# The per-tile phase of a cross-attention and mixture-of-experts kernel: mask, maxima, norms and instruction orders rewritten

**Profile.** One profiled execution on the slowest core, in us unless ns is written; L12 is line 12 of the kernel. 1 busy time (PEld: TensorE's weight loads), 2 busy tenths in 40 slices (PEclk: granted clock), 3 DMA queues, 4 the chain that ended last, 5 costly groups with the idle time before them and its releaser, 6 DMA issues.

```text
span 626.8 us, 13733 instructions
## 1 busy us (share of the span) xinstructions
PE 537.5 (86%) x3197; PEld 458.7 (73%) x3198; DVE 372.9 (59%) x925; ACT 265.8 (42%) x523; POOL 299.5 (48%) x464
## 2 busy tenths in 40 slices
PE   2579998898897840599999999599999999999993
PEld 1367887777785720488888888588788888888883
DVE  1936798998998448556534436644744643347441
ACT  1145665555555223445423325723623633236230
POOL 5354666776777454633544433254355254442222
PEclk9769999999999555699999999899999999999998
DMA  7810000000000014741111155326016011260000
GB/s 217 231 81 1 26 27 18 26 25 17 25 25 27 18 34 109 230 142 35 53 35 50 42 177 184 120 79 213 25 50 228 29 55 37 70 215 25 20 23 24
DMA packets 25603, 48.04 MB, mean 77 GB/s; under 512 B 10560, under 2 KB 18652, under 8 KB 25440
## 3 DMA queue, kind: packets, MB, share of 16 engines
q1 hardware_dynamic: 15552, 33.54, 17.1%
q0 software_dynamic: 7360, 13.19, 6.9%
q10 hardware_dynamic: 2656, 0.91, 0.7%
HBM read 39.30 MB, written 9.38 MB: 78 GB/s over the span
## 4 chain that ended last, share of the span: by engine, by line
PE 49%; DMA 6%; issue 4%; DVE 1%; POOL 0%; ACT 0%; SPq 0%; POOLq 0%; DVEq 0%; ACTq 0%
PE psum L1189 15%; PE psum L1190 14%; PE psum L1191 14%; PE psum L1219 4%; DMA split_w<-in_experts 4%; PE psum L1228 1%; DMA blk<-lists 0%; DMA rows<-z_rows,gather_at 0%; DMA so_far<-out_x,add_at 0%; DVE split_w L989 0%; DMA lists<-pair,pos 0%; ACT split_w L686 0%; DVE o_sb L1004 0%; POOL out_x L587 0%; ACT xnT L710 0%
## 5 line engine op out<-in xcount | busy, mean ns | idle before, releaser
L1189 PE MATMUL psum<-split_w,tb_hi 128*128 x288 | 117.7, 409 | 7.2 <-issue 5.3
L1190 PE MATMUL psum<-split_w,tb_hi 128*128 x288 | 113.6, 395 | 0.0
L1191 PE MATMUL psum<-split_w,tb_lo 128*128 x288 | 113.5, 394 | 0.0
L587 POOL DMA_INDIRECT out_x<-o_sb,add_at x36 | 36.8, 1023 | 134.5 <-DVE o_sb L1004 132.6
L1189 PE MATMUL psum<-split_w,aT_hi 128*128 x288 | 85.1, 295 | 7.0 <-DVE aT_lo L1012 6.9
L1012 DVE TENSOR_TENSOR aT_lo<-psum,aT_hi 128x512 fp32r<-128x512 f32 x72 | 46.3, 684 | 66.1 <-ACT aT_hi L701 65.5
L1190 PE MATMUL psum<-split_w,aT_hi 128*128 x288 | 82.2, 285 | 0.0
L1191 PE MATMUL psum<-split_w,aT_lo 128*128 x288 | 82.0, 285 | 0.0
L989 DVE TENSOR_TENSOR split_w<-split_w (+1 forms) x48 | 55.9, 1221 | 33.1 <-ACT split_w L686 30.9
L1189 PEld LDWEIGHTS psum<-split_w,tb_hi 128*128 128x128 f32 x288 | 54.8, 190 | 18.9 <-issue 9.2
L1191 PEld LDWEIGHTS psum<-split_w,tb_lo 128*128 128x128 f32 x288 | 54.7, 190 | 11.7
(11 more groups left out here) (164 smaller groups left out, 1055.9 us busy)
## 6 DMA issues: line engine op xcount, KB each, us to landing
split_w<-in_experts SPq DMA_DIRECT2D x28, 768.0 KB
split_w<-in_experts SPq DMA_DIRECT2D x1, 3072.0 KB
x_sb<-in_x SPq DMA_DIRECT2D x8, 256.0 KB, 5.7
z_rows<-rows SPq DMA_DIRECT2D x16, 128.0 KB
out_x<-x_sb SPq DMA_DIRECT2D x16, 128.0 KB
ceil_f<-in_mask ACTq DMA_DIRECT2D x2, 308.0 KB, 12.0
blk<-lists POOLq DMA_DIRECT2D x36, 1.0 KB
rows<-z_rows,gather_at POOLq DMA_INDIRECT x36
```

The source lines that it names most:

```text
L587: nc.gpsimd.indirect_dma_start(out_rows, bass.IndirectOffsetOnAxis(ap=add_at[:, c.par, :], axis=0), y[:, c.par, :], None, bounds_check=TOK ...
L1189: nc.tensor.matmul(dst, hi, w_hi, start=first, stop=False)
L1190: nc.tensor.matmul(dst, hi, w_lo, start=False, stop=False)
L1191: return nc.tensor.matmul(dst, lo, w_hi, start=False, stop=last)
```

**Timings so far.**

| what | value |
|---|---|
| median of three runs | 627.03 us |
| the profiled execution: time, span | 628.44 us, 626.8 us |
| mean granted TensorE clock | 0.927 of full speed |
| busy, share of the span: PE, weight loads, DVE, ACT, POOL | 86%, 73%, 59%, 42%, 48% |
| the chain that ended last: PE, DMA | 49%, 6% of the span |
| first score matmul of phase 1 | 25.25 us |
| last issue of a list write of phase 1 | 240.44 us |
| first expert matmul of phase 2 | 257.42 us |

**Reference program.**

```python
x = x + xattn(layernorm(x), ctx, ctx, mask, ...)       # 16 heads, scores/4, where(mask == 0, -1e9, scores), softmax, @ Wo.T + bo
x = x + ffn(layernorm(x), ...)

def ffn(x, ...):
    h = x + layer_norm(x, ln1_g, ln1_b) @ attn_w.T      # so x is normalized twice in a row
    t = layer_norm(h, ln2_g, ln2_b)
    top_vals, top_idx = top_k(t @ gate_w.T, 2)
    rw = softmax(top_vals)
    out = sum over e of comb[:, e] * ((silu(t @ gate[e].T) * (t @ up[e].T)) @ down[e].T)
    return h + out
```

**Modification.** Phase 1 is rewritten on all four engines; phase 2 is left alone. The mask becomes a bf16 tile of 0 or -1e30 that TensorE adds into the scores' banks by a product with a bf16 identity. The scores are computed in four strips of 32 rows, each in a bank of its own, with two heads of a strip told apart by zeros (`k_pair`); the heads are reordered by permuting columns of Wv, bv and rows of Wo on the host. VectorE takes the maxima and subtracts them straight from PSUM, in two parts of two banks. The second of the two norms in a row takes its scale from the first's variance: one power with two exponents' bases in place of a set of statistics of its own. The query product moves from QK to XT, the sum `x1` and its statistics from LN2 to PROJ, `h` from MIX to LN2, the router's `max` and `max_index` from LIST to MIX; each engine's order is new, and the transposed weights use banks 0 to 2 of the scores.

```diff
-BANK_HEADS = 512 // KEYS
+ROW_GROUPS, PAIR = 4, 2
+STRIP = P // ROW_GROUPS
+BANK_HEADS = KD * PAIR
@@ gpsimd: two column roots for norm 1, none for norm 2; no subtraction; before and tokens taken over
-            def inverse_root(norm, t, used=None):
+            def root(norm, t, used=None, used_count=0):
...
+                if norm == 1:
+                    width, steps_ = 2, 2
+                    nc.gpsimd.tensor_scalar(var_eps[norm][:, par, 1:2], mv[norm][:, par, 1:2], 1.0 + EPS, EPS * EPS, ALU.mult, ALU.add).then_inc(eps[norm], 1)
...
-                        nc.gpsimd.tensor_tensor(s3[:, h0:h1, :], s3[:, h0:h1, :],
-                                                s_max[:, par, h0:h1].unsqueeze(2).to_broadcast([P, h1 - h0, KEYS]),
-                                                ALU.subtract).then_inc(sub_done, 1)
+                    nc.gpsimd.tensor_tensor(before[:, 1 - par, :], before[:, par, :], chosen[:, par, :], ALU.add).then_inc(before_done, 1)
+                    nc.gpsimd.tensor_copy(pair[:, par, :, 0], of(tokens, t7)).then_inc(tok_done, 1)
+                if within(t4, TILES):
+                    root(1, t4, xf_done, number(t4) - 1)
+                if within(t5, TILES):
+                    root(3, t5, z2_done, number(t5) - 1)
+                if within(t0, TILES):
+                    root(0, t0, xn_done, number(t0) - 1)
@@ scalar: z goes to VectorE, e_sum comes; order xn, e2, e_sum, oT, xnT, uT, exp 0, qT, exp 1, tT, pT x3
-                if within(t5, TILES):
-                    norm_apply(2, z[:, t5[1], :], xf[:, t5[1], :], t5, z_done)
+                    nc.scalar.activation(e2[:, t7[1], :], top[:, t7[1], 0:1], ACT.Exp, bias=top[:, t7[1], 1:2], scale=-1.0).then_inc(e2_done, 1)
+                    nc.scalar.activation(e_sum[:, t7[1], :], e2[:, t7[1], :], ACT.Copy, bias=1.0).then_inc(esum_done, 1)
@@ vector, per tile: order o_rec, z, o_sb, top_f, x statistics, hot, chosen, scores, x1, place, h, picked, ..., xf, max, z2, max_index, shift
+                    nc.vector.reduce_max(s_max[:, t2[1], h0:h1].rearrange("p (g s) -> p g s", g=PART_BANKS), bank_pair(part), AX_X).then_inc(max_done, 1)
...
+                    dve.wait_ge(max_done, 2 * number(t2) + part + 1)
+                    nc.vector.tensor_tensor(
+                        s_sb[:, t2[1], h0 * KEYS:h1 * KEYS].rearrange("p (g s k) -> p g s k", g=PART_BANKS, s=BANK_HEADS), bank_pair(part),
+                        s_max[:, t2[1], h0:h1].rearrange("p (g s) -> p g s", g=PART_BANKS).unsqueeze(3).to_broadcast([P, PART_BANKS, BANK_HEADS, KEYS]),
+                        ALU.subtract).then_inc(s_done, 1)
...
+                    norm_apply(1, z[:, t5[1], :], of(x1_sb, t5), t5, 1, z_done)
-                    norm_stats(2, xf[:, t5[1], :], t5)
-                    norm_moments(2, t5)
-                    norm_shift(2, t5)
-                    nc.vector.tensor_tensor(before[:, 1 - par, :], before[:, par, :], chosen[:, par, :], ALU.add).then_inc(before_done, 1)
-                    nc.vector.tensor_tensor(... s_sb <- psum, ceil_f ... ALU.min).then_inc(s_done, 1)   # both parts
-                    nc.vector.tensor_copy(pair[:, par, :, 0], of(tokens, t7))
+                    maxima(0); below_maxima(0); maxima(1); below_maxima(1)
@@ vector, before the tiles
-                for q in range(HALF_HEADS):
-                    nc.vector.tensor_scalar(k_diag[:, :, m, q, :],
+                for q in range(PAIR):
+                    nc.vector.tensor_scalar(k_pair[:, :, m, q, :],
-            nc.vector.tensor_scalar(ceil_f[:, :, :], mask_i, 0.0, 3e38, ALU.not_equal, ALU.mult).then_inc(ceil_step, 1)
-            nc.vector.tensor_scalar(ceil_f[:, :, :], ceil_f[:, :, :], NEG / SCALE, None, ALU.add).then_inc(ceil_step, 1)
+            nc.vector.tensor_scalar(masked[:, :, :], mask_i, 0.0, NEG, ALU.is_equal, ALU.mult).then_inc(mask_done, 1)
@@ tensor, per tile: order scores, ranks, oT, xnT, uT, wo, q, aw, wait for s_done, tT, pT 0 and 1, logits, pT 2, values
+                    wait_count(pe, s_done, 2 * n)
+                    if within(t6, TILES):
+                        wait_count(pe, topi_done, number(t6))
+                    wait_count(pe, pT_done, PT_ROUNDS * (n - 1))
+                    for r in range(ROW_GROUPS):
+                        nc.tensor.matmul(bank[r][:, 0:BANK_SCORES], ident_b[:, :],
+                                         of(masked, t2).unsqueeze(1).to_broadcast([P, BANK_HEADS, KEYS]), start=True, stop=False,
+                                         skip_group_check=True)
+                    for m in range(KD):
+                        pe.wait_ge(q_done, KD * n + m + 1)
+                        for r in range(ROW_GROUPS):
+                            last = nc.tensor.matmul(bank[r][:, m * PAIR * KEYS:(m + 1) * PAIR * KEYS],
+                                                    qT[r * STRIP:(r + 1) * STRIP, par, m, :],
+                                                    k_pair[r * STRIP:(r + 1) * STRIP, par, m, :, :].rearrange("p q k -> p (q k)"),
+                                                    start=False, stop=m == KD - 1, skip_group_check=True)
+                    last.then_inc(s_ps, 1)
+                if within(t7, TILES):
+                    pe.wait_ge(chosen_done, number(t7) + 1)
+                    wait_count(pe, place_done, number(t7))
+                    if within(t4, TILES):
+                        pe.wait_ge(o_done, number(t4) + 1)
+                    nc.tensor.matmul(ranks_ps, below[:, :], chosen[:, par, :], start=True, stop=False)
...
+                if within(t2, TILES):
+                    pe.wait_ge(s_done, 2 * number(t2) + 2)
+                if within(t6, TILES):
+                    pe.wait_ge(z2_done, number(t6) + 1)
+                    wait_count(pe, topi_done, number(t6))
+                    transposed(mix_bank, z2[:, t6[1], :]).then_inc(tT_ps, 1)
+                if within(t3, TILES):
+                    pe.wait_ge(p_done, 2 * number(t3) + 2)
+                    weights_T(0).then_inc(pT_ps, 1)
+                    weights_T(1).then_inc(pT_ps, 1)
```

More of the change, by code:

```diff
@@ L163, in xattn_moe @@
         bank = [psum[:, i, :] for i in range(8)]
+        mix_bank, o_bank, h_bank, qx_bank, proj_bank = bank[3], bank[4], bank[5][:, 0:D], bank[6], bank[7][:, 0:D]
+        logits_ps, ranks_ps = mix_bank[:, D:D + EXPERTS], o_bank[:, HEADS * VW:HEADS * VW + EXPERTS]
         ident = sb("ident", [P, P])
@@ L177, in xattn_moe @@
         bo_sb = sb("bo", [P, D])
-        stats = sb("stats", [P, 2, 6])
+        stats = sb("stats", [P, 4, 6])
         mv = [sb(f"mv{i}", [P, 2, 2]) for i in range(4)]
-        var_eps = [sb(f"var_eps{i}", [P, 2]) for i in range(4)]
-        rstd = [sb(f"rstd{i}", [P, 2]) for i in range(4)]
+        var_eps = [sb(f"var_eps{i}", [P, 2, 2]) for i in range(4)]
+        rstd = [sb(f"rstd{i}", [P, 2, 2]) for i in range(4)]
         shift = [sb(f"shift{i}", [P, 2]) for i in range(4)]
@@ L626, in tiles @@
             def tiles(it):
-                t0, t1, t2, t3, t4, t5, t6, t7 = (back(it, lag) for lag in (LN1, XT, QK, PV, PROJ, LN2, MIX, LIST))
+                t1, t2, t3, t4, t5, t6, t7 = (back(it, lag) for lag in (XT, QK, PV, PROJ, LN2, MIX, LIST))
                 def weights_out(r):
@@ L633, in weights_out @@
                     act_e.wait_ge(pT_ps, PT_ROUNDS * number(t3) + r + 1)
[L634 to L648, removed]
+                    nc.scalar.activation(pT[:, t3[1], c0:c0 + n, :], bank[r][:, 0:n * P], ACT.Copy).then_inc(pT_done, 1)
@@ new lines, in exponentials @@
+                def exponentials(part):
+                    c0, c1 = part * PART_HEADS * KEYS, (part + 1) * PART_HEADS * KEYS
+                    act_e.wait_ge(s_done, 2 * number(t2) + part + 1)
+                    nc.scalar.activation(p_sb[:, t2[1], c0:c1], s_sb[:, t2[1], c0:c1], ACT.Exp, scale=SCALE).then_inc(p_done, 1)
+                if within(t1, TILES):
+                    act_e.wait_ge(sh[0], number(t1) + 1)
+                    nc.scalar.activation(xn[:, t1[1], :], of(x_sb, t1), ACT.Identity, bias=shift[0][:, t1[1]:t1[1] + 1],
+                                         scale=rstd[0][:, t1[1], 0:1]).then_inc(xn_done, 1)
@@ L649, in tiles @@
                 if within(t7, TILES):
-                    act_e.wait_ge(gap_done, number(t7) + 1)
-                    nc.scalar.activation(e2[:, t7[1], :], gap[:, t7[1], :], ACT.Exp).then_inc(e2_done, 1)
-                if within(t5, TILES):
-                    norm_apply(2, z[:, t5[1], :], xf[:, t5[1], :], t5, z_done)
+                    act_e.wait_ge(topi_done, number(t7) + 1)
+                    nc.scalar.activation(e2[:, t7[1], :], top[:, t7[1], 0:1], ACT.Exp, bias=top[:, t7[1], 1:2], scale=-1.0).then_inc(e2_done, 1)
@@ L658, in tiles @@
                     act_e.wait_ge(xnT_ps, number(t1) + 1)
-                    nc.scalar.activation(xnT[:, t1[1], :, :], bank[6][:, 0:D], ACT.Copy).then_inc(xnT_done, 1)
-                if within(t3, TILES):
```

(232 more changed lines are left out.)

185 lines of the change are left out of this document (79 added, 106 removed).

**Outcome.** Faster: a run takes 3.2% less time than it did.

The changed kernel takes 607.7 us (median of four, 605.83 to 612.32) against 627.47 us; the ratio is 0.968, 95% interval 0.965 to 0.971: 3.2% faster. The profiled execution took 606.99 us with a span of 605.4 us and a mean granted clock of 0.934.

What follows compares the result with a forecast made beforehand. It took VectorE and TensorE together to fill phase 1's 11.6 us tile, with the expert blocks following; 20 us from tiles, about 3 from preparation and perhaps 2 from the drain made 25 us, giving 602 us, range 588 to 618 us.

Steps and rivals of the forecast that it cites:

- VectorE at about 8 us a tile: Phase 1, changed kernel: VectorE's work per tile, estimated at about 8 us once the queueing behind GpSimd goes.
- Two engines fill the tile: Phase 1 before: TensorE (busy 33.3 of 37 us) and VectorE (34.0) together fill the 11.6 us tile.
- The forecast of 9.6 us for TensorE in the new tile: Phase 1: TensorE's work per tile falls from about 10.6 to 9.6 us, with strips and mask matmuls.
- The strips overlap: Phase 1 scores: 2.24 us of matmuls per tile become two overlapping rounds near 0.3 us, in four 32-row strips.
- A 10.2 us tile, 20 us over 14 tiles: Phase 1: tile period of 10.2 us; about 14 full tiles times 1.4 us saves 20 us.
- The wait of the ranks for VectorE's `chosen`: Phase 1, TensorE in order: ranks wait for VectorE's `chosen` and `o_sb`, about 0.6 us within the 10.2 us period.
- 3 us from the preparation: Preparation: 12 of 16 key copies and a mask pass go, then a wait for the values' memory round trip; saves about 3 us.
- 2 us from the drain: Drain, 220 to 260 us, a chain of latencies at half clock: perhaps 2 us saved.
- The sum: Whole kernel: 20 us from tiles, about 3 from preparation, perhaps 2 from drain; 25 us in total, giving 602 us.

**Why the prediction came close, and which of its steps missed.**

- **The main cause.** The tile got shorter because GpSimd no longer subtracts the maxima. While that subtraction ran (1.74 us), VectorE's 16-element product `picked` took 1.68 us instead of 0.17, and the sums that TensorE waited for stood behind it. With the subtraction alone left out of the kernel before, it took 603.3 us, ratio 0.957; with the subtraction kept but its result unused, 626.1 us, ratio 0.994. So the hold-up, and only to 0.6% the extra step to the exponential, was the price. No run excludes that GpSimd's load delayed VectorE by its late inverse roots instead, but the traces speak against it: VectorE waited 2.3 us for them in 104 us with the subtraction and 2.0 us in 94 us without it. What the other parts of the rewrite, such as the shorter second norm and the moved stages, give by themselves was not tried. The Trainium skill, page "SBUF — State Buffer", section "Who interferes with whom", says that a VectorE instruction with two inputs in SBUF contends with a GpSimd instruction that reads SBUF; the trace agrees, with 1.68 against 0.17 us.
- **VectorE at about 8 us a tile.** Held: 82.16 us of 100, at 10.0 us a tile, is 8.2 us.
- **"Two engines fill the tile".** This reading of the profile missed: VectorE alone set the tile before. TensorE's 0.90 of an 11.56 us tile is 10.4 us (the prediction has 10.6), but part of that was stretched by waiting: with the same products and the subtraction gone, it was busy throughout and the tile took 9.9 us. Less work for TensorE alone, its score products in the faster fp32r form (0.85 instead of 2.24 us), left a tile at full clock at 11.60 us and made the kernel slower, 633.5 us, ratio 1.005. The forecast of 9.6 us for TensorE in the new tile started from the stretched figure and came out at 9.3; that the forecast tile still fits is in part luck.
- **The strips overlap.** Held: the score products took 0.81 us where the same products over full rows took 2.26, a factor of 2.8 (two rounds near 0.3 us had been forecast). The Trainium skill, page "TensorE: Matmul & The Clock Gate", part 3 on packing small matmuls, gives 3.07 for four row tiles of 512 columns; here, at 154 columns, 2.8 was measured. But the 0.7 us of the mask product was new work for TensorE, and so the strips did not add a gain to that of VectorE; they kept it. With the strips undone in the changed kernel it took 629.3 us, ratio 0.999; its tile at full clock was about 10.8 us long instead of 10.0, and the rest of the loss lies in tiles at a lower clock and in 1.3 us ahead of the first tile.
- **A 10.2 us tile, 20 us over 14 tiles.** Held in sum: from tile 0's to tile 15's first pass the kernel took 142.7 us instead of 162.7, 20.0 us. From tile 5 on it is 1.37 us a tile; the second tile alone comes 4.6 us sooner after the first. Its scores no longer stand behind the transposes of the first tile's weights, but that this order is the cause is not shown: in the old order, with the subtraction kept and unused, it came 4.2 us sooner. The wait of the ranks for VectorE's `chosen`, put at 0.6 us a tile, was 5.7 us in ten tiles.
- **3 us from the preparation.** This step failed: the first pass came 0.75 us later. The prediction saw that the values' way through memory bounds it, but not that the change starts that way later: VectorE, in order, waited 4.0 us for a root that GpSimd now takes behind a 2.34 us bias sum, and so laid out the values at 18.07 instead of 15.65 us. With the root put ahead again the values came 2.0 us earlier, but the kernel took 610.1 us, which shows no gain.
- **2 us from the drain.** 4.8 us were gained up to the last tile's `place` and 3.4 us lost between it and the first expert matmul, so 1.4 us were left, near the forecast. Of the 3.4 us, 1.0 lies ahead of the last list write, where VectorE now waits for a copy that moved to GpSimd (0.75 us for the last tile), 1.0 between that write and the first read of a list, and 1.1 in that read, which took 4.05 instead of 2.92 us. Loads of expert weights run beside the gathers in both kernels (0.61 of the DMA time from 220 to 240 us, and from 240 to 260 us before); what they cost was not tried.
- **The sum.** Forecast were 25 us: 20, 3 and 2. Between the two traces it is 21.4: 20.0 from the tiles, 0.75 lost ahead of them, 1.4 from the drain, and 0.8 behind it.

**What to carry to other kernels.**

When an instruction takes ten times its own time in one stretch and not in another, look for the engine that runs beside it: here a GpSimd pass of 2.4 us a tile held up another engine, and leaving it out (ratio 0.957) was worth more than the whole rewrite (0.968). A second engine with a high busy share may only be waiting for the first: relief of it alone gained nothing. Before work is moved to an engine to free another, its share after the relief is what counts; here the mask put 0.7 us a tile on TensorE, which the strips (0.81 instead of 2.26 us) had to pay for.

**What the runs showed of the hardware.**

Less work on TensorE made the kernel slower. With its score products in fp32r (0.85 instead of 2.24 us), the granted clock had a mean of 0.66 between 120 and 140 us. That is a mix of the two levels, 2.4 GHz (1.00) from 120 to 124 us and 1.2 GHz (0.50) from 126 to 138 us, and one tile took 14.3 us. Ahead of that fall, from 120 to 124 us, TensorE was busy 1.76 of 4 us; with VectorE's hold-up also gone the clock was 1.00 there and the tile 9.8 us. But a low busy share is not the whole of it: in the changed kernel with the strips undone, the mean clock from 112 to 116 us was 0.57 although TensorE had been busy 7.83 of the 8 us before. What lowers the clock is left open.

In the first 50 us the clock rose at other times in each kernel. As a mean of 25 to 50 us it was 0.70 in the changed kernel and 0.59 in the one with the first root put ahead, two that differ by one order; there one tile took 3.3 us longer, more than the 2 us that the earlier start gave.
